# A new order of all pieces in the joint loop of cross attention and feed-forward

### What is the reference?

```python
def _L0_xattn_ref(query, key, value, Wq, bq, Wk, bk, Wv, bv):
    q = jnp.einsum('bld,de->ble', query, Wq) + bq
    k = jnp.einsum('bld,de->ble', key, Wk) + bk
    v = jnp.einsum('bld,de->ble', value, Wv) + bv
    attn = jax.nn.softmax(jnp.einsum('bqe,bke->bqk', q, k), axis=-1)
    return jnp.einsum('bqk,bke->bqe', attn, v)

def _L0_ffn_ref(hidden_states, wi, bi, wo, bo, lora_A, lora_B, gate_w, gate_b):
    logits = jnp.einsum('bsd,ed->bse', hidden_states, gate_w) + gate_b
    scores = jax.nn.softmax(logits, axis=-1)
    top_v, top_i = jax.lax.top_k(scores, TOP_K)          # 2 of 8 experts
    val_sum = top_v.sum(axis=-1)
    for e in range(E):
        gate = (top_i == e).sum(axis=-1) * val_sum
        inter = x @ wi.T + bi + (x @ lora_A[e].T) @ lora_B[e].T
        out = out + gate[..., None] * (relu(inter) @ wo.T + bo)
    return out

x = x + _L0_attn_ref(_layernorm(x), ...)
x = x + _L0_xattn_ref(_layernorm(x), ctx_512, ctx_512, ...)
x = x + _L0_ffn_ref(_layernorm(x), ...)
```

### What does the change do?

The lists of all five engines in the joint loop get another order and partly other lags. The piece first(j) is cut in two: first(j) multiplies by wi, and the new piece adapted(j) adds the first adapter part; with second(j) a block has three parts. The banks are dealt out anew, so that scores, turn_p and crossed share bank 0, the adapters and logits bank 1, turn_f, value and the masks bank 2, and turn_context, turn_cx and queries bank 3; the hidden blocks use banks 6, 5, 4, 5 in place of 4, 5, 6, 4. Waits on readers of a bank follow. In f_rank the comparisons, the product with tril and the masks are made for both tiles of a unit in one instruction. Bank numbers in the ScalarE and VectorE pieces change alike and are left out below, as are some of the waits.

```diff
-            over_units(sp, UNITS, [(0, but_first_two(load_context)), (0, but_first_two(load_x1)), (4, store_out)])
+            over_units(sp, UNITS, [(0, but_first_two(load_x1)), (0, but_first_two(load_context)), (4, store_out)])
...
             def turn_cx(u):
                 pe.wait_ge(c_norm, nth(u, 1, 1))
-                if u.has(1):
-                    pe.wait_ge(c_olo, nth(u, 1, 0))
-                turn(bank[0], c_xn).then_inc(c_turned, 1)
+                pe.wait_ge(c_clo, nth(u, 1, 1))
+                turn(bank[3], c_xn).then_inc(c_turned, 1)
...
+            HB = (6, 5, 4, 5)
+
             def first(j):
                 def emit(u):
+                    pe.wait_ge(f_lo, nth(u, 1, 1))
                     if j == 3:
-                        pe.wait_ge(f_hsd, nth(u, 4, 1))
+                        pe.wait_ge(f_hsd, nth(u, 4, 2))
                     elif u.has(1):
-                        pe.wait_ge(f_hsd, nth(u, 4, (0, -2, -1)[j]))
-                    acc = lambda c: bank[4 + j % 3][:, c * T:(c + 1) * T]
+                        pe.wait_ge(f_hsd, nth(u, 4, (-3, 0, -1)[j]))
                     for c in range(2):
                         for k in range(KD):
-                            product(pe, acc(c), lambda p: wiT[p][:, k, (2 * j + c) * P:(2 * j + c + 1) * P],
+                            product(pe, bank[HB[j]][:, c * T:(c + 1) * T],
+                                    lambda p: wiT[p][:, k, (2 * j + c) * P:(2 * j + c + 1) * P],
                                     lambda p: f_xT[u.slot][p][:, k, :], c == 0 and k == 0, False, True)
-                    if j == 0:
-                        pe.wait_ge(f_adlo, nth(u, 1, 1))
+                return emit
+
+            def adapted(j):
+                def emit(u):
+                    pe.wait_ge(f_adlo, nth(u, 1, 1))
                     for c in range(2):
-                        ins = product(pe, acc(c), lambda p: lbT[p][:, (2 * j + c) * P:(2 * j + c + 1) * P],
+                        ins = product(pe, bank[HB[j]][:, c * T:(c + 1) * T],
+                                      lambda p: lbT[p][:, (2 * j + c) * P:(2 * j + c + 1) * P],
                                       lambda p: f_adT[u.slot][p][:, 0, :], False, False, True)
                     ins.then_inc(f_base, 1)
                 return emit
...
-            over_units(pe, UNITS, [(4, fed(2)), (1, turn_cx), (3, first(0)), (4, fed(3)), (2, turn_f), (1, turn_context),
-                                   (1, queries), (3, first(1)), (2, adapters_in), (1, scores), (3, second(0)), (3, first(2)),
-                                   (2, turn_logits), (3, second(1)), (3, fed(0)), (1, turn_p), (3, first(3)),
-                                   (2, turn_masks), (1, value), (3, second(2)), (3, fed(1)), (1, crossed), (3, second(3))])
+            over_units(pe, UNITS, [(4, fed(1)), (1, scores), (3, first(1)), (3, first(2)), (0, turn_context), (2, turn_f),
+                                   (3, adapted(0)), (3, adapted(1)), (3, adapted(2)), (1, turn_p), (2, adapters_in),
+                                   (3, second(0)), (3, second(1)), (1, value), (0, turn_cx), (2, turn_logits), (4, fed(2)),
+                                   (1, crossed), (3, first(3)), (4, fed(3)), (0, queries), (2, first(0)), (3, adapted(3)),
+                                   (3, second(2)), (3, fed(0)), (3, second(3)), (2, turn_masks)])
...
-            over_units(act, UNITS, [(4, high(3)), (1, c_split), (3, relu(0)), (2, f_normalise), (2, f_split), (1, c_context),
-                                    (1, c_queries), (3, relu(1)), (2, f_adapters), (1, c_exps), (3, high(0)), (3, relu(2)),
-                                    (2, f_exps), (3, high(1)), (1, c_psplit), (3, relu(3)), (2, f_adhigh), (1, c_osplit),
-                                    (3, high(2)), (0, c_normalise)])
+            over_units(act, UNITS, [(2, c_osplit), (4, high(0)), (1, c_split), (3, f_exps), (4, relu(2)), (1, c_queries),
+                                    (4, high(1)), (4, relu(3)), (4, high(2)), (2, f_normalise), (3, f_adhigh), (4, high(3)),
+                                    (1, c_exps), (2, f_split), (0, c_context), (3, relu(0)), (3, relu(1)), (1, c_psplit),
+                                    (0, c_normalise), (2, f_adapters)])
...
-                for i in range(TT):
-                    mine = f_sc[:, i, :].rearrange("p (e o) -> p e o", o=1).broadcast_to([P, EX, EX])
-                    other = f_sc[:, i, :].rearrange("p (o j) -> p o j", o=1).broadcast_to([P, EX, EX])
-                    dve.tensor_tensor(f_gt[:, i], other, mine, ALU.is_gt)
-                    ins = dve.tensor_tensor(f_eq[:, i], other, mine, ALU.is_equal)
-                link(u, ins)
-                for i in range(TT):
-                    ins = dve.tensor_tensor(f_eq[:, i], f_eq[:, i], tril[:, :, :], ALU.mult)
-                link(u, ins)
+                mine = f_sc[:, :, :].rearrange("p i (e o) -> p i e o", o=1).broadcast_to([P, TT, EX, EX])
+                other = f_sc[:, :, :].rearrange("p i (o j) -> p i o j", o=1).broadcast_to([P, TT, EX, EX])
+                dve.tensor_tensor(f_gt[:, :, :, :], other, mine, ALU.is_gt)
+                link(u, dve.tensor_tensor(f_eq[:, :, :, :], other, mine, ALU.is_equal))
+                equal = f_eq[:, :, :, :].rearrange("p i e j -> p i (e j)")
+                link(u, dve.tensor_tensor(equal, equal, tril[:, :, :].rearrange("p (o e) j -> p o (e j)", o=1)
+                                          .broadcast_to([P, TT, EX * EX]), ALU.mult))
...
-            over_units(dve, UNITS, [(4, total(3)), (2, c_residual), (2, f_moments), (1, c_low), (2, f_low), (1, c_clow), (1, c_usplit),
-                                    (4, f_residual), (1, c_constant), (1, c_max), (3, total(0)), (2, f_shift), (3, total(1)), (2, f_rank),
-                                    (1, c_plow), (2, f_gate), (2, f_masked), (1, c_olow), (2, f_adlow), (3, total(2)), (0, c_moments)])
+            over_units(dve, UNITS, [(2, f_moments), (4, total(2)), (1, c_usplit), (4, total(3)), (1, c_constant), (3, f_masked),
+                                    (1, c_max), (3, f_adlow), (0, c_moments), (2, f_low), (3, f_gate), (0, c_clow), (1, c_plow),
+                                    (3, total(0)), (3, total(1)), (1, c_olow), (2, f_shift), (0, c_low), (1, c_residual),
+                                    (2, f_rank), (4, f_residual)])
...
-            over_units(pool, UNITS, [(4, remainder(3)), (2, f_rstds), (1, c_constant), (1, c_natural), (1, c_with_bias),
-                                     (3, remainder(0)), (3, remainder(1)), (3, remainder(2)), (0, c_rstds)])
+            over_units(pool, UNITS, [(4, remainder(3)), (0, c_rstds), (0, c_natural), (3, remainder(0)), (0, c_with_bias),
+                                     (3, remainder(1)), (0, c_constant), (1, f_rstds), (3, remainder(2))])
```

More of the change, by code:

```diff
@@ L800, in turn_context @@
                 if u.has(1):
-                    pe.wait_ge(c_yd, nth(u, 2, 0))
+                    pe.wait_ge(c_ulo, nth(u, 1, 0))
                 for i in range(TT):
-                    ins = pe.transpose(bank[1][:, i * P:(i + 1) * P], c_c[:, u.slot, i, :], identf[:, :])
+                    ins = pe.transpose(bank[3][:, i * P:(i + 1) * P], c_c[:, u.slot, i, :], identf[:, :])
                 ins.then_inc(c_cturned, 1)
@@ L807, in queries @@
                 pe.wait_ge(c_lo, nth(u, 1, 1))
-                if u.has(1):
-                    pe.wait_ge(c_plo, nth(u, 1, 0))
                 for k in range(KD):
@@ L817, in scores @@
                 pe.wait_ge(c_clo, nth(u, 1, 1))
+                if u.has(1):
+                    pe.wait_ge(c_yd, nth(u, 2, 0))
                 for i in range(TT):
-                    ins = product(pe, bank[1][:, i * T:(i + 1) * T],
+                    ins = product(pe, bank[0][:, i * T:(i + 1) * T],
                                   lambda p: c_uT[p][:, i * P:(i + 1) * P],
@@ L825, in turn_p @@
                 pe.wait_ge(c_pd, nth(u, 2, 2))
-                pe.wait_ge(c_ulo, nth(u, 1, 1))
-                turn(bank[3], c_p).then_inc(c_pturned, 1)
+                turn(bank[0], c_p).then_inc(c_pturned, 1)
             def value(u):
@@ L832, in value @@
                 if u.has(1):
-                    pe.wait_ge(f_ad_, nth(u, 1, 0))
+                    pe.wait_ge(f_lo, nth(u, 1, 0))
                 for k in range(TT):
-                    ins = product(pe, bank[0][:, 0:T], lambda p: c_ch[p][:, k, :],
+                    ins = product(pe, bank[2][:, 0:T], lambda p: c_ch[p][:, k, :],
                                   lambda p: c_pT[p][:, k, :], k == 0, k == TT - 1)
@@ L841, in crossed @@
                 for i in range(TT):
-                    ins = product(pe, bank[1][:, i * D:(i + 1) * D],
+                    ins = product(pe, bank[0][:, i * D:(i + 1) * D],
                                   lambda p: c_oT[p][:, i * P:(i + 1) * P], lambda p: xwv[p][:, :])
@@ L854, in adapters_in @@
```

(46 more changed lines are left out.)

### What did one profiled run look like?

How to read it: one execution, slowest core, us unless ns; L and a number is a source line. 1 busy time by engine, 2 the same in 40 slices (tenths; PEclk the granted TensorE clock), 3 DMA queues, 4 the chain that set the end, 5 groups by cost and what they waited for, 6 DMA issues and landing times.

```text
span 969.2 us, 22130 instructions
## 1 busy us (share of the span) xinstructions
PE 703.3 (73%) x8346; PEld 635.1 (66%) x8346; DVE 516.9 (53%) x1317; ACT 367.3 (38%) x814; POOL 327.2 (34%) x393
## 2 busy tenths in 40 slices
PE   5886875665683566664588778877887778887877
PEld 4664764554572566663487777877787777776877
DVE  5655632222121777763545666556765666556642
ACT  4463631211121444432344334434344334444332
POOL 0222310000005988832324423433334423434222
PEclk9897975555557777786589999899999999999999
DMA  8387794566511233330000000000000000000000
GB/s 235 76 173 200 178 191 68 81 115 127 100 52 62 88 98 106 111 103 16 28 7 28 11 29 17 28 27 11 16 27 27 11 27 16 27 22 1 12 12 22
DMA packets 86568, 62.65 MB, mean 65 GB/s; under 512 B 30681, under 2 KB 83169, under 8 KB 86497
## 3 DMA queue, kind: packets, MB, share of 16 engines
q1 hardware_dynamic: 85536, 58.50, 24.4%
q10 hardware_dynamic: 960, 3.15, 1.8%
HBM read 36.47 MB, written 25.17 MB: 64 GB/s over the span
## 4 chain that ended last, share of the span: by engine, by line
PE 38%; issue 25%; DVE 20%; POOL 7%; ACT 7%; DMA 2%; SPq 1%; DVEq 1%; POOLq 0%; ACTq 0%
PE banks L599 21%; PE banks L710 4%; PE banks L728 4%; PE banks L743 3%; DVE f_hs L1523 2%; PE banks L652 2%; POOL f_hT_lo L1659 2%; ACT f_xn L1057 2%; DMA xin<-in_x_dram 1%; DVE m_t L1328 1%; POOL c_rs L1570 1%; DVE m_at L1321 1%; ACT c_xn L1057 1%; DVE f_ad L1506 1%; DVE m_n L1315 1%
## 5 line engine op out<-in xcount | busy, mean ns | idle before, releaser
L1659 POOL TENSOR_TENSOR f_hT_lo<-f_hs,f_hT_hi 128x512 fp32r<-128x512 f32 x64 | 82.9, 1296 | 293.7 <-ACT f_hT_hi L1156 291.9
L599 PE MATMUL banks<-woT_hi,f_hT_lo 128*128 128x256 f32 x256 | 75.5, 295 | 39.5 <-POOL f_hT_lo L1659 39.5
L1289 DVE TENSOR_TENSOR h_sm<-banks,blockmask 128x1024 f32<-128x1024 f32 x32 | 37.7, 1219 | 112.0 <-PE banks L710 112.0
L1570 POOL TENSOR_TENSOR m_rh<-m_ms,mhalf 128x32 f32<-128x32 f32 x16 | 88.4, 5523 | 1.3
L1144 ACT ACTIVATE f_h<-banks,bic 128x256 f32<-128x256 f32 x128 | 53.5, 469 | 90.2 <-PE banks L599 90.1
L599 PEld LDWEIGHTS banks<-woT_hi,f_hT_lo 128*128 128x128 f32 x256 | 48.5, 189 | 46.0 <-POOL f_hT_lo L1659 40.8
L599 PE MATMUL banks<-f_xT_hi,wiT_lo 128*128 128x256 f32 x256 | 76.4, 298 | 0.0
L599 PE MATMUL banks<-f_xT_lo,wiT_hi 128*128 128x256 f32 x256 | 73.6, 288 | 0.0
L599 PE MATMUL banks<-f_adT_hi,lbT_lo 128*128 128x256 f32 x256 | 73.6, 287 | 0.0
L599 PE MATMUL banks<-f_xT_hi,wiT_hi 128*128 128x256 f32 x256 | 73.6, 287 | 0.0
L599 PE MATMUL banks<-woT_lo,f_hT_hi 128*128 128x256 f32 x256 | 72.3, 283 | 0.0
(11 more groups left out here) (261 smaller groups left out, 2183.2 us busy)
## 6 DMA issues: line engine op xcount, KB each, us to landing
qk_scratch<-p_qk SPq DMA_DIRECT2D x32, 256.0 KB, 2.5
h_qk<-qk_scratch SPq DMA_DIRECT2D x20, 256.0 KB, 8.8
xin<-in_x_dram SPq DMA_DIRECT2D x8, 512.0 KB, 5.1
v_scratch<-p_v SPq DMA_DIRECT2D x16, 256.0 KB, 4.1
h_v<-v_scratch SPq DMA_DIRECT2D x16, 256.0 KB, 8.1
attn_scratch<-h_wn SPq DMA_DIRECT2D x16, 256.0 KB, 5.8
m_w<-attn_scratch SPq DMA_DIRECT2D x16, 256.0 KB, 2.7
m_x<-in_x_dram SPq DMA_DIRECT2D x16, 256.0 KB, 2.9
```

What stands on the lines that cost most here:

```text
L599: ins = pe.matmul(acc, left(a), right(b), start=first and n == 0, stop=last and n == 2, skip_group_check=skip)
L1289: dve.tensor_tensor(h_sm[:, r, 2 * s:2 * s + 2], pairs[s][:, :, :], blockmask[:, :].rearrange("p (o n) -> p o n", o=1).broadcast_to([P, 2, ...
L1570: pool.tensor_tensor(out_ap, tmp, mhalf[:, 0:width], ALU.pow).then_inc(done, 1)
L1659: pool.tensor_tensor(lo, f_hs[:, j % 2], hi.bitcast(F32), ALU.subtract).then_inc(f_hlo, 1)
```

### How fast was the old version?

| | |
|---|---|
| median of 3 runs | 973.57 us (968.28 to 973.58) |
| the profiled execution's own time | 970.9 us |
| its span | 969.2 us |
| mean granted clock of TensorE | 0.85 |
| busy over the span: PE, DVE, ACT, POOL | 703.3 (73%), 516.9 (53%), 367.3 (38%), 327.2 (34%) us |

### Faster or slower?

The edit saved 13.2% of the run time.

The changed kernel takes 843.59 us (842.42 to 846.76, 4 runs) beside 973.03 us before (968.28 to 973.58, 4 runs): a ratio of 0.8677, 95% interval 0.8639 to 0.8714, so 129 us or 13% less. The profiled execution took 842.42 us, its span is 840.7 us, the mean granted clock 0.84, that of before 0.85.

The account below looks back on a forecast made before the run. TensorE was taken to set the joint loop's pace, standing 5.9 us a unit before late results. 15 x (29.8 - 24.4) = 81 us, less about 8 for filling and draining, gave 73 us less: 901 us, between 880 and 936.

Parts of the forecast that it names:

- the mechanism forecast: Joint loop: other work and separate banks between producer and consumer bring results roughly 1 us or more before TensorE needs them.
- all six results for which TensorE had waited: Joint loop, 13 units: hidden-block low halves 32.6 us, normalised input 17.1, context-product low half 9.6, three smaller 8.9, 5.5, 3.4.
- a sum to be removed: TensorE's waits in the joint loop, 77.1 / 13 = 5.9 us a unit, nearly all to go.
- 15 x (29.8 - 24.4) = 81 us: Joint loop: 15 intervals between units, each shortened from 29.8 to an estimated 24.4 us, before filling and draining.
- The interval before, 29.8 us: Old joint loop: time between units, taken as (888.7 - 441.1) / 15 = 29.8 us.
- The interval after, 24.4 us: New joint loop: about 23.4 us of TensorE's own work plus about 1 us of remaining waits a unit.
- 1 us of waits a unit: New joint loop: TensorE waits expected to remain, about 1 us a unit.
- The 23.4 us that the prediction gave TensorE's own work: New joint loop: TensorE's work a unit, about 23.4 us once the stalls' exposed pipeline tails go too.
- The 8 us for filling and draining: Ends of the joint loop: one unit spread over more of the pipeline returns about 8 us of the gain.
- The strongest way to the other side: In-order lists: ScalarE or VectorE stalls on a late result, the wait runs round; near 985 us, slower given 0.06.

### Why was the prediction right in direction and too small?

**The main cause of the outcome** is that the new lists, taken together and with the banks they need, open the ring in which the engines waited for each other: TensorE's waits for late results in the joint loop go from 5.9 us a unit (77.1 us over 13 units) to practically none (0.3 us over the 280 us read after), and the time from one unit to the next goes from 30.8 to 23.2 us at a granted clock of 1.00 in both. A unit has 200 matmuls, and 23.2 us is what they take back to back (116 ns each): from 510 to 780 us TensorE is busy 269.95 of 270 us. Eight units of the kernel before:

```profile
641.67:888.15 246.48, 198.18 (x1600) 187.22 (x1600) 155.82 (x458) 104.86 (x240) 94.16 (x136) 1.00 0.07 21
```

The columns are the length, then the busy time (x instructions) of TensorE's matmuls, its weight loads, VectorE, ScalarE and GpSimd, the granted clock, DMA share and GB/s. So of the 7.6 us saved in a unit, (246.48 - 198.18) / 8 = 6.0 are idle time of TensorE, and the other 1.6 are busy time, 198.18 / 8 = 24.8 against 23.2 us for the same 200 matmuls. These 1.6 us should be the pipeline that runs out and starts again at each wait, which was not tested by itself. This was the mechanism forecast: all six results for which TensorE had waited are now there in time. The forecast was 901 us, the result 843.6.

**Not the shorter ranking.** With the old tile-by-tile ranking in the new order the kernel took 845.9 us (ratio 0.8707 against 0.8677, intervals overlapping). The new ranking alone in the old order gave 7 us.

**Only the arrangement as a whole.** With one piece moved in the old order to cover the largest wait the kernel took 966.6 us; with a second move, which made the normalised input early too, 962.0 us. In a stretch of 380 us TensorE's waits were 75.1 us before, 75.3 with one move, 71.3 with two: for the most part they changed place. The prediction counted the waits as a sum to be removed, and that came out with all of them removed at once. With the changed kernel's third part of the first layer glued back, 31 us returned; with one hand-off exposed in it, 18 us. The new deal of the banks and the new lags were not put back by themselves, so how much of the gain the order could have had without them stays open.

**The step that failed is the sum, "15 x (29.8 - 24.4) = 81 us"** (15 intervals between 16 units, each 5.4 us shorter), with 8 us taken off for filling and draining. It gave 73 us, and 129 were measured. Where the time went:

| from the two spans | before | after | difference |
|---|---|---|---|
| start to first c_xn | 441.1 | 440.0 | -1.1 |
| three intervals of filling (first to fourth c_xn) | 75.7 | 44.5 | -31.3 |
| twelve intervals (fourth to sixteenth) | 371.3 | 276.6 | -94.7 |
| last c_xn to the end | 81.1 | 79.6 | -1.4 |
| span | 969.2 | 840.7 | -128.5 |

The twelve intervals were forecast at 12 x 5.4 = 65 us and gave 94.7, 30 us more. Filling, start and draining were forecast at 3 x 5.4 - 8 = 8 us and gave 33.8, 26 us more. Three terms were mis-sized:

- The interval before, 29.8 us, was the mean from the first unit to the last, with the short intervals of the filling in it. In the eight units above it is 246.48 / 8 = 30.8 us.
- The interval after, 24.4 us, kept 1 us of waits a unit. None remained: 23.2 us. The 23.4 us that the prediction gave TensorE's own work were right. The share of the weight loads says the same: 187.22 of 246.48 us over eight units before, 76%, times 30.8 us is 23.4.
- The 8 us for filling and draining were not lost. A unit is spread over more steps, as forecast: from the last c_xn to the end the kernel takes 79.6 / 23.2 = 3.4 intervals in place of 81.1 / 30.8 = 2.6. But each is shorter, so draining stayed as long as it was. And the three intervals of filling shortened by 31 us, where 16 were in the sum. The start of the loop in ScalarE's timeline (start, length, what ran), before and then after:

```profile
441.14 1.09 ACT L1057 ACTIVATE c_xn<-c_x,c_nm,c_rs 128x256 f32<-128x256 f32 x2 [6.89 <-POOL c_nm L1614]
...
459.72 1.09 ACT L1057 ACTIVATE c_xn<-c_x,c_nm,c_rs 128x256 f32<-128x256 f32 x2 [3.52 <-POOL c_nm L1614]
...
```

```profile
440.01 1.09 ACT L1066 ACTIVATE c_xn<-c_x,c_nm,c_rs 128x256 f32<-128x256 f32 x2 [2.67 <-POOL c_nm L1624]
...
452.37 1.09 ACT L1066 ACTIVATE c_xn<-c_x,c_nm,c_rs 128x256 f32<-128x256 f32 x2 [0.21 <-POOL c_nm L1624]
...
```

In the old list of VectorE the statistics of the next unit (c_moments) stand last, behind the low half of this unit's context product. In the filling this makes the units follow one another: the second unit's statistics (c_st) start at 456.6 us, right behind that low half (c_oT_lo) at 456.2. In the new list they stand in the middle and start at 449.2. VectorE's timeline before, then after:

```profile
456.23 0.43 DVE L1216 TENSOR_TENSOR c_oT_lo<-banks,c_oT_hi 128x256 fp32r<-128x256 f32 x1 [2.15 <-ACT c_oT_hi L1103]
456.57 0.74 DVE L1205 BATCH_NORM_STATS2 c_st<-c_x 128x6 f32<-128x256 f32 x2
```

```profile
449.22 0.75 DVE L1216 BATCH_NORM_STATS2 c_st<-c_x 128x6 f32<-128x256 f32 x2
```

So the second normalised input comes 12.4 us after the first in place of 18.6. In the old order with the two moves, where the statistics still stand behind that low half, it came 18.6 us after. The clock goes with it. Windows of the filling, before and then after:

```profile
core 0: us, PE busy (x) PEld busy (x) DVE busy (x) ACT busy (x) POOL busy (x), PEclk, DMA share, GB/s
...
450.00:460.00 10.00, 4.41 (x16) 3.42 (x16) 4.20 (x13) 2.28 (x7) 1.40 (x4) 0.50 0.00 0
...
470.00:480.00 10.00, 4.02 (x17) 3.07 (x18) 7.86 (x33) 2.62 (x8) 0.00 (x0) 0.59 0.01 2
480.00:490.00 10.00, 5.90 (x27) 5.36 (x26) 3.37 (x11) 2.64 (x6) 6.52 (x13) 0.56 0.10 27
```

```profile
450.00:460.00 10.00, 6.53 (x30) 5.32 (x31) 5.39 (x15) 3.77 (x9) 5.94 (x11) 0.67 0.10 26
...
470.00:480.00 10.00, 7.28 (x48) 6.90 (x49) 8.82 (x27) 2.99 (x8) 3.51 (x6) 0.84 0.12 39
480.00:490.00 10.00, 9.72 (x83) 9.48 (x82) 7.03 (x22) 6.78 (x17) 3.66 (x7) 0.99 0.01 2
```

Between 480 and 490 us the old kernel has TensorE busy 5.9 of 10 us at a clock of 0.56, close to the lower level of 1.2 GHz; the new one 9.7 us at 0.99, the level of 2.4 GHz. The 6.2 us between the first two inputs are the earlier statistics; how much of the other 25 us is the earlier start of each unit and how much the clock was not separated. By the Trainium skill (TensorE: Matmul & The Clock Gate, "What's actually happening") the array is throttled by default and activity releases it; these rows agree, 0.50 where it was busy 4.4 of 10 us and 0.99 where it was busy 9.7.

**The strongest way to the other side,** a stall that runs round the ring of lists (985 us), did not come; the new lists have no such stall. The old lists were the ones with such a ring.

The Trainium skill (Perfetto Trace Analysis, "Identifying the Most-Contended Engine") advises judging how close TensorE is to its limit by the share of its weight loads (and by the work done per time) and not by matmul busy time, since matmuls are pipelined. The trace agrees: in the steady loop before, matmul busy time was 198.18 of 246.48 us, 80%, and would leave 24.8 us a unit; the weight loads, 76%, leave 23.4, and 23.2 was measured.

### What carries over to other kernels?

When several engines execute in-order lists and wait for each other, first ask how far the fullest engine is from full in one steady period; that difference is what a new order can bring, here 7.6 of 30.8 us. Do not expect it in instalments: follow the chain of waits until it comes back to the same tile, and move pieces until it no longer closes, since covering one wait here mostly moved it. And price the steady period from intervals in the steady loop, with the filling as its own term: here the new order took 41% off the three filling intervals and 25% off a steady one.

### What did the runs show of the hardware that was not expected?

TensorE held about 260 matmuls per 30 us at a granted clock of 1.00 in every window from 510 to 820 us. With the old lists the clock dipped although the engine was over 80% busy: in the kernel before once, in the unit from 608.6 to 641.7 us, which had 0.90 and took 33.1 in place of 30.8 us; with the new ranking alone in the old order it stayed at 0.94 to 0.95 in each of the six units from 699 to 883 us; with two moves in the old order three of the ten units from 572 to 880 us had 0.95 and took 31.8 us, the others 1.00 and 30.3 to 30.5. What set off these dips was not tried.
